# A new order of steps, PSUM banks and engine shares for a diffusion-conditioned scan and attention block

**Profile.** One profiled execution on the slowest core, in us unless ns is written; L12 is line 12 of the kernel. 1 busy time (PEld: TensorE's weight loads), 2 busy tenths in 40 slices (PEclk: granted clock), 3 DMA queues, 4 the chain that ended last, 5 costly groups with the idle time before them and its releaser, 6 DMA issues.

```text
span 240.4 us, 5176 instructions; the slowest of 8 cores (235.1 to 240.4 us)
## 1 busy us (share of the span) xinstructions
PE 211.3 (88%) x1754; PEld 141.5 (59%) x1764; DVE 186.7 (78%) x371; ACT 171.9 (71%) x497; POOL 112.0 (47%) x81
## 2 busy tenths in 40 slices
...
## 3 DMA queue, kind: packets, MB, share of 16 engines
...
HBM read 5.53 MB, written 0.52 MB: 25 GB/s over the span
## 4 chain that ended last, share of the span: by engine, by line
PE 63%; ACT 15%; DVE 9%; issue 7%; DMA 3%; SPq 1%; DVEq 0%; ACTq 0%
PE ps L550 9%; PE ps L435 8%; PE ps L482 6%; PE ps L526 5%; PE ps L491 5%; PE ps L561 4%; PE ps L452 4%; ACT prob L712 3%; PE ps L507 3%; DMA x_row<-in_x 3%; PE ps L465 2%; PE ps L442 2%; PE ps L361 2%; PE ps L511 2%; ACT qk_sq L653 2%
## 5 line engine op out<-in xcount | busy, mean ns | idle before, releaser
L712 ACT ACTIVATE prob<-ps,nmax 128x128 f32<-128x128 f32 x128 | 45.0, 390 | 10.0 <-DVE nmax L967 9.8
L1156 POOL TENSOR_TENSOR qk_w<-qk_n,rot 128x512 f32<-128x512 f32 x24 | 33.3, 1410 | 27.5 <-DVE qk_n L952 27.5
L435 PE MATMUL ps<-wq,X 128*128 128x512 f32 x64 | 31.5, 628 | 2.7 <-ACT prob L712 2.7
L712 ACT ACTIVATION_READ_ACCUMULATOR prob<-ps,nmax 128x1 f32 x128 | 29.5, 230 | 0.0
L1167 POOL TENSOR_TENSOR prob<-prob,lrec 128x1024 f32<-128x1024 f32 x10 | 22.8, 2275 | 14.3 <-DVE lrec L974 14.3
L1145 POOL TENSOR_TENSOR qk_u<-qk_n,rot 128x1024 f32<-128x1024 f32 x10 | 25.0, 2505 | 4.2 <-PE ps L452 4.2
L361 PE MATMUL ps<-avg 128*128 128x128 f32 x54 | 12.0, 378 | 13.0 <-DVE qk_n L952 4.7
L653 ACT ACTIVATE qk_sq<-ps 128x1024 f32<-128x1024 f32 x16 | 16.6, 1037 | 9.4 <-PE ps L435 9.4
L967 DVE TENSOR_REDUCE nmax<-ps 128x8 f32<-128x1024 f32 x16 | 19.4, 1217 | 5.0 <-PE ps L482 5.0
L550 PE MATMUL ps<-work,w1s 128*128 128x256 f32 (+1 forms) x96 | 23.2, 386 | 0.0
L452 PE MATMUL ps<-idf,qk_u 128*128 128x128 f32 x128 | 20.0, 294 | 2.9 <-DVE qk_u L1011 0.9
(11 more groups left out here) (128 smaller groups left out, 473.4 us busy)
## 6 DMA issues: line engine op xcount, KB each, us to landing
...
wq<-in_wqkv SPq DMA_DIRECT2D x2, 768.0 KB, 11.2
...
wos<-in_wo SPq DMA_DIRECT2D x1, 512.0 KB, 11.4
...
```

Of the source, the lines that this page charges most:

```text
L435: last = mm(ps[:, bank_of[f"q_proj{t}", u] + j, :], X[:, u % SEQS, TILE * t:TILE * t + TILE], wq[:, u // SEQS, INNER * j:INNER * j + INNER ...
L712: last = f(prob[:, t, h, :], ps[:, bank_of[f"s_mm{t}", u] + h // 4, o], ACT.Exp, bias=nmax[:, t, h:h + 1], accum_out=lsum[:, t, h:h + 1])
L1156: last = g.tensor_tensor(both(qk_w[:, t, :])[:, :, :, a], both(qk_n[:, t, :])[:, :, :, b], rot[:, u // SEQS, t, 2:4, a].unsqueeze(2).broad ...
```

**Starting point.**

| what | value |
|---|---|
| time, median of 3 runs | 241.86 us (241.27 to 245.57) |
| profiled execution's own time | 242.21 us |
| span of its slowest core | 240.4 us (the other cores 235.1 to 239.0) |
| TensorE (PE) matmul busy | 211.3 us, 88% |
| VectorE (DVE) busy | 186.7 us, 78% |
| ScalarE (ACT) busy | 171.9 us, 71% |
| GpSimd (POOL) busy | 112.0 us, 47% |
| idle products on the constant (PE L361) | 54 instructions, 12.0 us |
| chain that ended last, by engine | PE 63%, ACT 15%, DVE 9%, issue 7%, DMA 3% |

**Task.**

```python
mod = (silu(c) @ wmod).reshape(32, 6, 1, 128)          # sa, ca, ga, sb, cb, gb
h = layernorm(x) * (1 + ca) + sa
x = x + ga * attn_ref(h)                                # the scan block
h = layernorm(x) * (1 + cb) + sb
x = x + gb * ffn_ref(h)                                 # the two layers

def attn_ref(x):
    x_in, z = split(x @ W_in.T); x_in = tanh(x_in); z = sigmoid(z)
    dt = sigmoid((x_in @ W_x.T)[..., :1] * W_dt[:, 0] + b_dt)
    a = exp(-softplus(dt))
    h[t] = a[t] * h[t-1] + (1 - a[t]) * x_in[t]         # scan
    return layernorm(h * z) * gamma + beta + x

def layer(x):                                           # 8 heads of 64, windows of 64
    q, k, v = split(shift_token(x) @ wqkv)
    q, k = rotary_xpos(l2norm(q) * qs, l2norm(k) * ks)
    x = x + local_attention(q, k, v) @ wo
    h = layernorm(shift_token(x)) * lg + lb
    a, g = split(h @ w1 + b1)
    return x + (a * gelu(g)) @ w2 + b2
```

**Modification.** The lists of all four compute engines are written anew; nothing else differs: the same steps run once each, with other neighbours, banks and, for the steps that two engines can do, other engines. The first part of each list is shown, with the whole of GpSimd's; the rest is reordered in the same manner. Counted over the whole diff:

| | before | after |
|---|---|---|
| idle products (before: 6, 1, 3, 3, 1, 1, 3, 3, 6; after: 6, 1, 2, 2, 2, 1) | 27 | 14 |
| table switches on ScalarE | 21 | 19 |
| rotation: `rot_u` / `rot_w` / `rot` on VectorE, of 16 each | 6 / 4 / 11 | 12 / 6 / 10 |
| `s_norm` on VectorE, of 16 | 6 | 8 |
| copies `v_sb`, `qT`, `kT`, `oT`, `pT` on VectorE | 38 | 26 |

```diff
 ORDER = {
     "tensor": """
-        mod_mm.0@0+6 outer_mm.0@1 b_T0.0@0 gate_mm.0@2 b_z.0@1 b_x.0@3 b_T0.1@4 b_dtmm.0@3+1 b_x.1@2 b_T0.2@1
-        b_z.1@0 b_dtmm.1@2 b_x.2@3 b_z.2@0 b_dtmm.2@3 b_mean1.0@3+3 b_var1.0@3+3 b_T0.3@0 b_x.3@3+1 b_z.3@1
-        b_dtmm.3@3+1 b_mean2.0@1 b_mean1.1@0 b_mean1.2@3 b_var2.0@0 b_var1.1@1 b_var1.2@3 b_mean1.3@2
-        b_mean2.1@3+3 q_proj0.0@1 b_mean2.2@3 q_proj1.0@4 b_var2.1@3 v_proj1.0@0 b_var2.2@6 v_proj0.0@3
-        b_var1.3@6 v_proj1.1@6+3 q_proj1.1@0 q_proj0.1@5 q_proj1.2@3 v_proj0.1@2 v_proj1.2@7 v_proj0.2@2
-        kT_mm1.0@0+6 qT_mm1.0@1 kT_mm0.0@5 qT_mm0.0@1 b_mean2.3@0 s_mm1.0@5 s_mm0.0@0 q_proj0.2@5 kT_mm1.1@0
...
+        mod_mm.0@0+6 outer_mm.0@1 b_T0.0@0+1 gate_mm.0@1 b_z.0@2 b_x.0@3 b_T0.1@4 b_T0.2@5 b_dtmm.0@3 b_x.1@6
+        b_x.2@1 b_dtmm.1@6 b_z.1@0 b_z.2@1 b_dtmm.2@3 b_mean1.0@3+2 b_var1.0@4+2 b_T0.3@3 b_mean1.1@4 b_x.3@5
+        b_z.3@1 b_dtmm.3@5 b_mean2.0@1 b_var2.0@1+2 b_mean1.2@5 b_var1.1@4 b_var1.2@3+1 q_proj0.0@4 b_mean2.1@3
+        q_proj1.0@0 b_mean1.3@3 b_var2.1@6 v_proj0.0@2 b_mean2.2@6 v_proj1.0@3 b_var1.3@6 b_var2.2@7 q_proj1.1@6
+        q_proj0.1@2 q_proj1.2@0 v_proj1.1@4 v_proj0.1@5 qT_mm1.0@4 kT_mm1.0@4 kT_mm0.0@4 qT_mm0.0@5 s_mm1.0@4
+        b_mean2.3@6 s_mm0.0@2 q_proj0.2@6 kT_mm1.1@4 kT_mm0.1@2 qT_mm1.1@3 v_proj0.2@5 pT_mm11.0@4 pT_mm10.0@3
...
     "scalar": """
-        table_gelu.0 half_tanh.0 table_exp.0 b_ln0.0 b_rstd0.0 b_h.0 b_ln0.1 b_rstd0.1 b_ln0.2 b_rstd0.2 b_ln0.3
-        table_gelu.0 b_gate.0 b_tanh.0 b_h.1 b_xs.0 b_dt.0 b_tanh.1 b_decay.0 b_gate.1 b_xs.1 b_dt.1 b_tanh.2
-        b_xs.2 b_gate.2 b_dt.2 b_decay.1 table_exp.0 b_rstd0.3 table_gelu.0 b_decay.2 b_sq1.0 table_exp.0
-        b_ln1.0 b_rstd1.0 b_xs.3 table_gelu.0 b_tanh.3 b_gate.3 b_dt.3 b_decay.3 b_sq2.0 b_sq1.1 b_sq1.2
-        table_exp.0 b_ln2.0 b_ln1.1 b_rstd2.0 b_rstd1.1 b_ln1.2 b_hB.0 b_rstd1.2 b_sq1.3 b_sq2.1 qk_sq0.0
-        b_sq2.2 qk_sq1.0 qk_ln0.0 b_ln2.1 v_sb1.0 b_ln2.2 qk_r0.0 b_rstd2.1 qk_ln1.0 b_rstd2.2 qk_r1.0 b_ln1.3
-        b_hB.1 b_rstd1.3 b_hB.2 v_sb1.1 qk_sq1.1 qk_sq0.1 qk_sq1.2 v_sb0.1 qk_ln0.1 qk_ln1.1 qk_r0.1 qk_r1.1
-        qk_ln1.2 qk_r1.2 qT1.0 kT0.0 b_sq2.3 s_exp1.0 s_exp0.0 qk_sq0.2 kT1.1 qT1.1 qT0.1 pT11.0 pT10.0 qk_ln0.2
-        kT0.1 qk_r0.2 pT01.0 pT00.0 v_sb0.2 s_exp1.1 b_ln2.3 b_rstd2.3 b_hB.3 s_exp0.1 c_sq.0 qk_sq1.3 pT10.1
...
+        table_gelu.0 half_tanh.0 table_exp.0 b_ln0.0 b_rstd0.0 b_h.0 b_ln0.1 b_rstd0.1 b_ln0.2 b_rstd0.2
+        table_gelu.0 b_tanh.0 b_h.1 b_gate.0 b_h.2 b_tanh.1 b_xs.0 b_dt.0 b_tanh.2 b_decay.0 b_dt.1 b_gate.1
+        b_decay.1 b_gate.2 b_dt.2 table_exp.0 b_ln0.3 b_xs.1 b_rstd0.3 b_sq1.0 b_xs.2 b_ln1.0 b_rstd1.0
+        table_gelu.0 b_tanh.3 b_gate.3 b_decay.2 b_dt.3 b_sq1.1 b_decay.3 b_sq2.0 table_exp.0 b_ln2.0 b_rstd2.0
+        b_xs.3 b_sq1.2 b_ln1.1 b_rstd1.1 b_ln1.2 b_rstd1.2 qk_sq0.0 b_sq2.1 qk_sq1.0 b_ln2.1 qk_ln0.0 b_rstd2.1
+        b_sq1.3 qk_r0.0 b_sq2.2 qk_ln1.0 qk_r1.0 b_ln1.3 b_ln2.2 b_rstd2.2 v_sb0.0 v_sb1.0 b_hB.2 qk_sq1.1
+        qk_sq0.1 b_rstd1.3 v_sb1.1 qk_ln1.1 qk_r1.1 qT1.0 v_sb0.1 qk_ln0.1 qk_r0.1 kT1.0 qk_sq1.2 qT0.0 kT0.0
+        qk_ln1.2 s_exp1.0 qk_r1.2 s_exp0.0 qk_sq0.2 kT1.1 qT1.1 kT0.1 pT11.0 b_sq2.3 pT10.0 qk_ln0.2 pT01.0
+        qk_r0.2 pT00.0 b_ln2.3 qT0.1 b_rstd2.3 v_sb0.2 oT1.0 s_exp1.1 v_sb1.2 b_hB.3 qT1.2 s_exp0.1 c_sq.0
+        qk_sq0.3 qk_sq1.3 c_ln.0 kT0.2 c_rstd.0 pT01.1 qk_ln1.3 qk_r1.3 pT00.1 qk_ln0.3 qk_r0.3 oT1.1 oT0.1
...
     "vector": """
-        consts_set.0 b_stats.0 silu_set.0 b_aggr.0 vec_set.0 b_xn0.0 mod_first.0 b_stats.1 outer_set.0 b_stats.2
-        b_aggr.1 b_stats.3 b_aggr.2 b_xn0.1 b_aggr.3 mod_set.0 b_xn0.2 b_h.2 b_a.0 b_w.0 b_scan.0 b_g.0 b_a.1
-        b_dev1.0 b_w.1 b_xn0.3 b_a.2 b_w.2 b_h.3 b_scan.1 b_xn1.0 b_scan.2 b_x1.0 b_g.1 b_g.2 b_dev2.0 b_dev1.1
-        b_a.3 b_dev1.2 b_w.3 b_scan.3 b_g.3 b_dev1.3 b_xn2.0 b_xn1.1 b_x1.1 b_dev2.1 b_x1.2 b_dev2.2 qk_ss0.0
-        qk_clip0.0 qk_ss1.0 qk_clip1.0 qk_na0.0 v_sb0.0 qk_nb0.0 qk_na1.0 b_xn2.2 qk_nb1.0 qk_nc0.0 qk_nc1.0
-        qk_n0.0 qk_n1.0 rot_w1.0 qk_ss1.1 qk_ss0.1 qk_clip1.1 b_x1.3 qk_clip0.1 rot_u0.0 qk_na0.1 qk_na1.1
-        rot0.0 qk_nb1.1 qk_ss1.2 qk_nc1.1 qk_nb0.1 rot1.0 qk_clip1.2 qk_n1.1 qk_nc0.1 qk_n0.1 kT1.0 qT0.0
-        b_dev2.3 s_max1.0 s_max0.0 qk_na1.2 rot_w0.1 qk_nb1.2 rot1.1 s_rec1.0 s_rec0.0 s_norm1.0 qk_ss0.2
-        qk_clip0.2 qk_nc1.2 qk_n1.2 qk_na0.2 qk_nb0.2 s_max1.1 oT0.0 oT1.0 v_sb1.2 qk_nc0.2 rot1.2 qk_n0.2
-        x_attn.0 s_rec1.1 s_max0.1 kT1.2 qT1.2 c_dev.0 rot_w0.2 s_rec0.1 rot0.2 pT11.1 qk_ss1.3 c_na.0 qk_ss0.3
...
+        consts_set.0 silu_set.0 b_stats.0 b_aggr.0 outer_set.0 mod_first.0 b_xn0.0 b_stats.1 b_aggr.1 b_stats.2
+        b_aggr.2 vec_set.0 b_xn0.1 b_xn0.2 mod_set.0 b_stats.3 b_w.0 b_a.0 b_scan.0 b_g.0 b_a.1 b_aggr.3 b_w.1
+        b_dev1.0 b_xn0.3 b_scan.1 b_g.1 b_h.3 b_x1.0 b_dev1.1 b_w.2 b_a.2 b_dev2.0 b_scan.2 b_a.3 b_g.2 b_w.3
+        b_scan.3 b_dev1.2 b_xn2.0 b_hB.0 b_g.3 b_x1.1 b_dev2.1 b_x1.2 qk_ss0.0 b_dev1.3 qk_clip0.0 qk_ss1.0
+        b_dev2.2 qk_clip1.0 qk_na0.0 b_hB.1 qk_na1.0 qk_nb0.0 qk_nb1.0 qk_nc1.0 qk_nc0.0 qk_n1.0 rot_u1.0
+        rot_w1.0 qk_n0.0 qk_ss1.1 qk_ss0.1 qk_clip1.1 rot_u0.0 qk_na1.1 qk_clip0.1 rot_w0.0 qk_na0.1 qk_nb1.1
+        rot0.0 qk_nb0.1 qk_nc1.1 qk_ss1.2 qk_n1.1 qk_clip1.2 qk_nc0.1 b_x1.3 qk_n0.1 rot_u1.1 s_max1.0 s_max0.0
+        rot1.1 b_dev2.3 qk_na1.2 rot_u0.1 qk_nb1.2 s_rec1.0 rot0.1 s_rec0.0 qk_nc1.2 s_norm1.0 qk_n1.2 qk_ss0.2
+        qk_clip0.2 rot_u1.2 rot_w1.2 qk_na0.2 s_max1.1 oT0.0 qk_nb0.2 qk_nc0.2 qk_n0.2 rot_w0.2 s_rec1.1
+        x_attn.0 s_max0.1 c_dev.0 kT1.2 rot_u0.2 rot0.2 pT10.1 s_rec0.1 pT11.1 qk_ss1.3 qT0.2 c_na.0 qk_clip1.3
...
     "gpsimd": """
-        rot_set.0 b_xh.0 b_xh.1 b_xh.2 rot_set.1 b_xh.3 b_xn1.2 b_xn2.1 b_xn1.3 rot_w0.0 rot_u1.0 rot_w1.1
-        rot_u0.1 rot_u1.1 rot0.1 s_norm0.0 rot_w1.2 rot_u1.2 b_xn2.3 rot_u0.2 s_norm1.1 s_norm0.1 c_z.0 rot_w1.3
-        rot_w0.3 rot1.3 rot0.3 s_norm1.2 c_z.1 rot_w1.4 rot_u0.4 rot_u1.4 s_norm0.3 c_z.2 rot_w1.5 rot_u0.5
-        rot_w0.5 s_norm1.4 c_z.3 rot_w1.6 rot_u1.6 rot_w0.6 rot1.6 s_norm0.5 s_norm1.5 rot_w0.7 rot_u0.7
-        rot_w1.7 rot1.7 s_norm0.6 c_z.4 s_norm0.7 c_z.5 c_z.6 c_z.7""",
+        b_xh.0 b_xn1.0 b_xh.1 b_xn1.1 b_xn1.2 b_xh.2 b_xh.3 rot_set.0 b_xn2.1 b_xn2.2 rot1.0 b_xn1.3 rot_w1.1
+        rot_w0.1 s_norm0.0 rot1.2 b_xn2.3 s_norm1.1 s_norm0.1 c_z.0 rot_w1.3 rot_w0.3 rot1.3 s_norm1.2 rot_set.1
+        c_z.1 rot_u1.4 rot_w1.4 rot0.4 s_norm0.3 c_z.2 rot_w1.5 rot_u1.5 rot_u0.5 rot_w0.5 rot0.5 c_z.3 rot_u0.6
+        rot_w0.6 rot_w1.6 s_norm0.5 rot_w0.7 rot1.7 s_norm0.6 s_norm1.6 c_z.4 c_z.5 c_z.6 c_z.7""",
 }
```

More of the change, by code:

```diff
@@ L62 @@
-        kT_mm1.0@0+6 qT_mm1.0@1 kT_mm0.0@5 qT_mm0.0@1 b_mean2.3@0 s_mm1.0@5 s_mm0.0@0 q_proj0.2@5 kT_mm1.1@0
[L63 to L81, removed]
-    "scalar": """
-        table_gelu.0 half_tanh.0 table_exp.0 b_ln0.0 b_rstd0.0 b_h.0 b_ln0.1 b_rstd0.1 b_ln0.2 b_rstd0.2 b_ln0.3
-        table_gelu.0 b_gate.0 b_tanh.0 b_h.1 b_xs.0 b_dt.0 b_tanh.1 b_decay.0 b_gate.1 b_xs.1 b_dt.1 b_tanh.2
-        b_xs.2 b_gate.2 b_dt.2 b_decay.1 table_exp.0 b_rstd0.3 table_gelu.0 b_decay.2 b_sq1.0 table_exp.0
-        b_ln1.0 b_rstd1.0 b_xs.3 table_gelu.0 b_tanh.3 b_gate.3 b_dt.3 b_decay.3 b_sq2.0 b_sq1.1 b_sq1.2
-        table_exp.0 b_ln2.0 b_ln1.1 b_rstd2.0 b_rstd1.1 b_ln1.2 b_hB.0 b_rstd1.2 b_sq1.3 b_sq2.1 qk_sq0.0
-        b_sq2.2 qk_sq1.0 qk_ln0.0 b_ln2.1 v_sb1.0 b_ln2.2 qk_r0.0 b_rstd2.1 qk_ln1.0 b_rstd2.2 qk_r1.0 b_ln1.3
-        b_hB.1 b_rstd1.3 b_hB.2 v_sb1.1 qk_sq1.1 qk_sq0.1 qk_sq1.2 v_sb0.1 qk_ln0.1 qk_ln1.1 qk_r0.1 qk_r1.1
-        qk_ln1.2 qk_r1.2 qT1.0 kT0.0 b_sq2.3 s_exp1.0 s_exp0.0 qk_sq0.2 kT1.1 qT1.1 qT0.1 pT11.0 pT10.0 qk_ln0.2
-        kT0.1 qk_r0.2 pT01.0 pT00.0 v_sb0.2 s_exp1.1 b_ln2.3 b_rstd2.3 b_hB.3 s_exp0.1 c_sq.0 qk_sq1.3 pT10.1
[L92 to L104, removed]
@@ L105 @@
-    "vector": """
-        consts_set.0 b_stats.0 silu_set.0 b_aggr.0 vec_set.0 b_xn0.0 mod_first.0 b_stats.1 outer_set.0 b_stats.2
-        b_aggr.1 b_stats.3 b_aggr.2 b_xn0.1 b_aggr.3 mod_set.0 b_xn0.2 b_h.2 b_a.0 b_w.0 b_scan.0 b_g.0 b_a.1
-        b_dev1.0 b_w.1 b_xn0.3 b_a.2 b_w.2 b_h.3 b_scan.1 b_xn1.0 b_scan.2 b_x1.0 b_g.1 b_g.2 b_dev2.0 b_dev1.1
-        b_a.3 b_dev1.2 b_w.3 b_scan.3 b_g.3 b_dev1.3 b_xn2.0 b_xn1.1 b_x1.1 b_dev2.1 b_x1.2 b_dev2.2 qk_ss0.0
-        qk_clip0.0 qk_ss1.0 qk_clip1.0 qk_na0.0 v_sb0.0 qk_nb0.0 qk_na1.0 b_xn2.2 qk_nb1.0 qk_nc0.0 qk_nc1.0
-        qk_n0.0 qk_n1.0 rot_w1.0 qk_ss1.1 qk_ss0.1 qk_clip1.1 b_x1.3 qk_clip0.1 rot_u0.0 qk_na0.1 qk_na1.1
-        rot0.0 qk_nb1.1 qk_ss1.2 qk_nc1.1 qk_nb0.1 rot1.0 qk_clip1.2 qk_n1.1 qk_nc0.1 qk_n0.1 kT1.0 qT0.0
-        b_dev2.3 s_max1.0 s_max0.0 qk_na1.2 rot_w0.1 qk_nb1.2 rot1.1 s_rec1.0 s_rec0.0 s_norm1.0 qk_ss0.2
-        qk_clip0.2 qk_nc1.2 qk_n1.2 qk_na0.2 qk_nb0.2 s_max1.1 oT0.0 oT1.0 v_sb1.2 qk_nc0.2 rot1.2 qk_n0.2
```

(45 more changed lines are left out.)

18 lines of the change are left out of this document (added).

**Predicted.** The prediction took TensorE to bound the kernel from about 100 us, with gains only in front: 241.9 - 2 (head) - 4.5 (first unit) + 1 (clock) = about 236 us, range 230.0 to 243.0.

**After the run.** New time over old: 0.938, so faster.

The new order takes 226.46 us (226.33 to 227.08) against 241.53 us (241.69 us with all four runs of the old kernel counted): a ratio of 0.938, 95% interval 0.9355 to 0.9406, or 15.1 us less. In the profiled executions the slowest core's span falls from 240.4 to 224.6 us; it is core 0 both times. The prediction of 236 us, range 230 to 243, had the direction, but 5.9 us where 15.1 us came.

The account below looks back on a forecast made before the run.

Parts of the forecast that it names:

- pricing the head by two visible waits: Head: VectorE's 1.33 us wait for the fourth sequence's rows and two ScalarE table switches of 1.28 us; 2 us counted.
- About half of the gain in front reaches the end: Unit 0: of 8 to 9 us, about half reaches the end, as products filling the gap remain: 4 to 5 us.
- The term for the first unit: Unit 0: another bank, no idle products, rotation parts on VectorE; transposes near 57 instead of 66 us, 8 to 9 less.
- the 4.5 us put into the sum: Unit 0's earlier transposes: the 4 to 5 us expected to reach the end, entered in the sum as 4.5 us.
- the 1 us charged: TensorE's clock: 13 fewer idle products let it sag longer, slowing projections; 1 us added to the time.
- the strongest reason for a slower kernel: First attention units: clock stays low without idle products, each projection costs 1.9 us more, time 247 us; slower given 0.12.
- No change in the TensorE-bound middle and the tail: From about 100 us: TensorE busy 24.39 of 25 us, so no new order shortens it by much; no change expected.

**Why the prediction was wrong.**

**The main cause of the gain is the head of the kernel, and the prediction sized it at 2 us where the runs show 8 to 10 at its end.** On the slowest core the first normalisation of q and k starts at 38.68 us instead of 48.58 us. With the new order put in for the scan block and the first projections alone, the kernel took 235.0 instead of 241.47 us, 6.5 us less; with the first attention unit in the new order too it was 9.1 us less, and with everything 15.1 us. The pieces of the slowest core's span add up as follows: 9.9 us up to the first normalisation, 5.3 us more up to the first row maxima of the scores, 2.9 us lost again up to the first attention output, 3.5 us from there to the end; 9.9 + 5.3 - 2.9 + 3.5 = 15.8 us, the fall of the span from 240.4 to 224.6 us. The 9.9 us are of one execution each; in two more profiles with the old head the last core's first normalisation stood at 46.9 and 47.1 us, and in three more with the new head at 39.0 to 39.3 us, so 8 to 10 us is what the runs show.

**The step that failed: pricing the head by two visible waits.** The prediction took VectorE's 1.33 us wait for the fourth sequence's rows and two table switches of 1.28 us, and counted 2 us of them. Both were real, but as heads of chains. The old ScalarE list put the fourth sequence's logarithm, which needs VectorE's statistics of the rows that are loaded last, ahead of the switch to the gelu table, which every gate of the scan needs. On the 8 cores VectorE took these statistics at 8.94 to 11.12 us, and the switch followed 1.7 to 1.9 us later, at 10.63 to 12.81 us. In the new kernel the switch stands at 9.5 to 10.9 us and the statistics come later, at 11.7 to 13.0 us. Further on in the old timeline of ScalarE, the root that was left over (L611) brought a pair of switches ahead of the first square (L601):

```profile
23.74 0.20 ACT L611 ACTIVATE x_rstd<-x_rstd 128x2 f32<-128x2 f32 x1
23.96 1.28 ACT L756 ACT_TABLE_LOAD   x1
25.25 0.51 ACT L646 ACTIVATE work<-work,biases 128x256 f32<-128x256 f32 x1
25.67 0.40 ACT L601 ACTIVATE work<-work 128x256 f32<-128x256 f32 x1
```

In the new one, one switch serves the root, the logarithm and the square:

```profile
18.30 1.28 ACT L753 ACT_TABLE_LOAD   x1
19.60 0.30 ACT L605 ACTIVATE x_rstd<-x_mv,biases 128x2 f32<-128x2 f32 x1
...
20.25 0.19 ACT L609 ACTIVATE x_rstd<-x_rstd 128x2 f32<-128x2 f32 x1
20.34 0.41 ACT L599 ACTIVATE work<-work 128x256 f32<-128x256 f32 x1
```

The square of the first sequence thus starts 5.3 us earlier on the slowest core (25.67 to 20.34 us): 1.9 us by the earlier gelu switch, 2.2 us as the steps from it to the next switch took 7.4 instead of 9.6 us, 1.2 us from there to the square. Taking away this pair of switches alone, in the old kernel, gave 1.9 us (238.99 instead of 240.88 us).

The rest of the head's gain was read from the slowest core's traces but not isolated by runs. From that square to the first sequence's second mean 1.8 us are won: the fourth sequence's steps, which stand ahead of this mean on TensorE in both lists, are done in time, so that it starts 0.5 us behind its input's end instead of 1.8 us. From this mean to the logarithm behind the next table switch it is 2.0 us: the old list put the squares of two other sequences between the first one's second square and the switch, so that it took 3.41 us from that square to the logarithm, and takes 1.71 us now. The last 0.8 us of the 9.9 lie between this logarithm and the first normalisation of q and k, where the first sequence's input to the layers is written by VectorE (0.84 us for both halves) instead of ScalarE (1.20 us).

The Trainium skill, "ScalarE: Activation LUTs", section "What ACT_TABLE_LOAD costs", gives about 1283 ns for a load and 1380 ns for a drain with it. The load agrees with the 1.28 us here; the drain does not show, as in the old trace the switch at 22.44 us follows an instruction that ended at 22.43 us and the next starts at 23.74 us. The measurement decides: 1.28 us each.

**What was missed with it: the slowest core sets the time.** The old head spread the cores: their first normalisations start between 44.0 and 48.6 us, the new ones between 37.6 and 39.0 us. The mean falls by 7.3 us (45.77 to 38.49), the slowest core's by 9.9 us. The prediction read one core alone. Old core 0, the slowest, took the fourth sequence's statistics 2.05 us later than core 2, and was 4.6 us behind it at the first normalisation; from 24 to 36 us its granted clock was 0.72, where core 2 had 1.00 from 22 to 34 us.

**"About half of the gain in front reaches the end" was wrong as a rule.** The prediction said it of the first unit's gain, of which 5.3 of 9.9 us were indeed left at the row maxima; but what is won in the head is not halved. The old list from the first attention output to the end took 148.7 to 149.4 us on every core of the old kernel, with the head alone new, without the idle products, and without the table pair, though its start moved between 80.7 and 91.5 us; what is won ahead of it arrives whole. (With the new order up to the first attention output three cores took 150.4 to 150.9 us, at a clock of 0.79 early in this part.) What does not arrive is lost in a known place, ahead of that point. With the new order up to the first scores and the old one behind, only 4.8 us arrived: a projection there waited 3.23 us for a bank held by the exponentials, the granted clock was 0.78 to 0.84, and the stretch from the first row maxima to the first attention output took 28.1 to 30.5 us instead of 20.5.

**The term for the first unit was right in mechanism, and too large as a net.** The first transposes start 7.2 us behind the first normalisation (38.68 to 45.87 us) instead of 17.1 us (48.58 to 65.65), 9.9 us less, where the prediction said 8 to 9; they start 6.0 us after the end of their tile's normalisation, as forecast. Of that, 5.3 us are left at the row maxima and 2.4 us at the first attention output, against the 4.5 us put into the sum. The six idle products that the old list issued ahead of these transposes were delay, as read from the chain: without them alone the old kernel took 239.27 instead of 241.47 us.

**The clock cost more than the 1 us charged.** In the new kernel the stretch from the first row maxima to the first attention output took 20.2 to 20.6 us on the three cores with mean clocks of 0.978 to 0.986, and 22.4 to 23.4 us on the five with 0.947 to 0.963. Two windows of the new kernel over just this stretch, of core 5 and of core 0:

```profile
55.35:75.64 20.29, 17.31 (x211) 11.70 (x212) 18.38 (x28) 17.34 (x68) 9.65 (x7) 0.99 0.00 1
```

```profile
55.90:79.28 23.38, 20.58 (x211) 13.62 (x212) 18.93 (x28) 17.46 (x68) 9.17 (x7) 0.80 0.00 1
```

The same 211 TensorE instructions took 17.31 us at a clock of 0.99 and 20.58 us at 0.80, and the stretch 20.29 and 23.38 us. So a low clock costs 2 to 3 us here, on the slowest core too. The prediction named a clock that stays low through the first attention units as the strongest reason for a slower kernel; it happened in part, and the head's gain covered it. That the fewer idle products lowered the clock, as the prediction had it, is not shown: with six of them taken out of the old kernel this stretch had a clock of 1.00 on five cores, where it was 0.92 on seven before. The Trainium skill, "TensorE: Matmul & The Clock Gate", Part 1, says that the throttled state is the default and activity releases it; the trace agrees, with TensorE of the new kernel's slowest core busy 7.62 of 12 us at a clock of 0.63 from 48 to 60 us, and 12 of 12 us at 1.00 from 72 to 84 us.

**"No change in the TensorE-bound middle and the tail" missed 3.5 us.** From the first attention output to the end, before and after:

```profile
91.54:240.40 148.86, 140.42 (x1373) 94.63 (x1376) 126.37 (x226) 113.19 (x348) 77.81 (x46) 1.00 0.06 14
```

```profile
79.28:224.60 145.32, 140.13 (x1348) 94.12 (x1348) 123.75 (x221) 115.51 (x354) 67.99 (x45) 1.00 0.06 16
```

TensorE's busy time is the same (140.42 and 140.13 us); its idle time falls from 8.4 to 5.2 us. All of this lies between the first and the last attention output (4.5 us idle before, 1.2 us after); in the tail behind it TensorE is idle 4.0 us in both, so of the prediction's statement the part on the tail held. A stretch that is 94% busy still had 3 us to give. With the old order up to the first scores and the new one behind, this part again took 145.1 to 145.4 us, but the stretch ahead of it grew from 20.5 to 24.8 us and the time stayed at 241.85 against 241.47 us; the new rest pays only behind a front that fits it. With the new order up to the first attention output and the old one behind, the kernel took 231.74 us, 5.3 us above the whole change.

Which of the moved copies, rotation parts and banks took those 3.2 us of idle time out was not tried, so the cause of this part stays open.
